# GRU of a dense stage: three PSUM banks in turn for the candidate product, one bank for the reset gate

**Profiler page.** How to read it: one execution, slowest core, us unless ns; L and a number is a source line. 1 busy time by engine, 2 the same in 40 slices (tenths; PEclk the granted TensorE clock), 3 DMA queues, 4 the chain that set the end, 5 groups by cost and what they waited for, 6 DMA issues and landing times. The chain is left out here.

```text
span 2696.3 us, 36503 instructions
## 1 busy us (share of the span) xinstructions
PE 2251.5 (84%) x7534; PEld 1230.1 (46%) x7534; DVE 1810.9 (67%) x3162; ACT 1360.2 (50%) x2429; POOL 1666.9 (62%) x1678
## 2 busy tenths in 40 slices
PE   6999999999999999999935555549996998688886
PEld 2444444444444444444423333326663665454544
DVE  4666565666666566566537777759995998566664
ACT  5766676776677677667612322215452444122222
POOL 3335665565666556565267777747765774666775
PEclk9999999999999999999966666669998999888888
DMA  3445554444434444444234434412221222111211
GB/s 118 128 120 114 110 130 121 119 129 118 123 116 132 119 121 127 119 124 118 89 88 115 117 109 114 114 44 54 56 54 37 61 56 51 41 43 47 50 48 43
DMA packets 263787, 251.74 MB, mean 93 GB/s; under 512 B 67112, under 2 KB 203329, under 8 KB 263738
## 3 DMA queue, kind: packets, MB, share of 16 engines
q1 hardware_dynamic: 203490, 206.22, 27.1%
q0 software_dynamic: 59200, 44.60, 7.6%
q10 hardware_dynamic: 1048, 0.40, 0.1%
HBM read 84.79 MB, written 166.80 MB: 93 GB/s over the span
## 5 line engine op out<-in xcount | busy, mean ns | idle before, releaser
L1439 PE MATMUL bank<-arena,Whh 128*128 128x500 f32 x1800 | 862.7, 600 | 46.4 <-DVE arena L981 29.8
L730 POOL TENSOR_TENSOR arena<-arena 128x500 f32<-128x500 f32 x300 | 373.4, 1245 | 484.1 <-ACT arena L1239 480.7
L1439 PEld LDWEIGHTS bank<-arena,Whh 128*128 128x128 f32 x1800 | 304.0, 191 | 430.6 <-DVE arena L981 243.2
L824 POOL DMA_INDIRECT work<-h_rows,row_stage x300 | 399.3, 1331 | 139.8 <-POOL row_stage L821 69.9
L966 DVE SCALAR_TENSOR_TENSOR bank<-bank,bias_h,arena 128x500 f32<-128x500 f32 x300 | 224.1, 747 | 334.4 <-PE bank L1439 294.3
L777 POOL DMA_INDIRECT arena<-h_rows,row_stage x200 | 255.5, 1278 | 94.4 <-issue 48.5
L1545 PE MATMUL bank<-work,Wet 128*128 128x500 f32 x600 | 274.4, 602 | 24.5 <-DVE work L1112 24.5
L1234 ACT ACTIVATE arena<-bank,bias_g 128x500 f32<-128x500 f32 x300 | 203.8, 679 | 144.1 <-PE bank L1439 144.1
L977 DVE SCALAR_TENSOR_TENSOR bank<-arena,bank 128x500 f32<-128x500 f32 x300 | 202.9, 676 | 40.4 <-ACT bank L1220 38.0
L1413 PEld LDWEIGHTS bank<-ident,arena 128*125 128x125 f32 x1200 | 174.4, 188 | 117.9 <-issue 116.6
L1239 ACT ACTIVATE arena<-bank,bias_g 128x500 f32<-128x500 f32 x300 | 204.4, 681 | 37.6 <-PE bank L1439 33.2
(11 more groups left out here) (183 smaller groups left out, 4106.3 us busy)
## 6 DMA issues: line engine op xcount, KB each, us to landing
h_rows<-arena SPq DMA_DIRECT2D x100, 448.0 KB
h_rows<-arena SPq DMA_DIRECT2D x200, 224.0 KB
arena<-in_x SPq DMA_DIRECT2D x100, 224.0 KB
out<-arena SPq DMA_DIRECT2D x100, 224.0 KB
h_rows<-work SPq DMA_DIRECT2D x75, 224.0 KB
work<-slot_type SPq DMA_DIRECT2D x25, 250.0 KB, 4.2
work<-slot_dst SPq DMA_DIRECT2D x24, 250.5 KB, 3.5
h_rows<-zero_rows SPq DMA_DIRECT2D x25, 224.0 KB
```

The costliest lines, as they stand in the source:

```text
L730: p.tensor_tensor(Keep[:, l % 2, :], Zg[:, l % 2, :], Fd[:, par * LANES + l, :] if s == 0 else Hd[:, l, :], ALU.mult).then_inc(d_keep, 1)
L824: p.indirect_dma_start(HG[:, b, j * D:(j + 1) * D], None, h_rows[t], bass.IndirectOffsetOnAxis(ap=row_stage[:, b, 0, j:j + 1], axis=0),).t ...
L1439: m.matmul(banks[3 * b + k][:, 0:T], Whh[:, k, :], state, start=True, stop=True).then_inc(d_mm, 1)
```

**Timings so far.**

- time, median of 3 runs: 2695.45 us (2695.34 to 2695.67)
- the profiled execution: 2698.1 us, span 2696.3 us
- TensorE matmul, busy: 2251.5 us (84%)
- TensorE weight load, busy: 1230.1 us (46%)
- VectorE, busy: 1810.9 us (67%)
- ScalarE, busy: 1360.2 us (50%)
- GpSimd, busy: 1666.9 us (62%)
- matmuls of line 1439, the units' three products: 1800, from 30.3 to 1337.8 us
- one group, 618.40 to 671.40 us: PE, VectorE, ScalarE, GpSimd busy: 50.44, 33.24, 37.36, 32.32 us of 53.00
- TensorE clock granted in that group: 1.00

**Reference program.**

```python
h = relu(layernorm(x));  x = x + attention_layer(h, edges)      # layer 0
h = relu(layernorm(x));  x = x + gated_graph_layer(h, edges)    # layer 1
# gated_graph_layer: 50000 nodes of width 128, 12500 edges
f = h
for _ in range(3):
    a = segment_sum(message_by_edge_type(h, src), dst)          # zero for nodes without edges
    r = sigmoid(a @ Wir + h @ Whr + b)
    z = sigmoid(a @ Wiz + h @ Whz + b)
    n = tanh(a @ Win + bi + r * (h @ Whn + bh))
    h = (1 - z) * n + z * h
out = sigmoid([h, f] @ iW + ib) * (h @ jW + jb)
```

**Change tried.** The reset gate gets one bank (0) for all lanes, z keeps two (1 and 2), and the candidate takes three (3 to 5) in turn by q. The waits follow: the candidate product of unit q waits for the new h of unit q-3, where it waited for that of q-2; the r product waits for the sigmoid of the unit just before, where it waited for that of two units before, and so in the readout.

```diff
--- before.py
+++ after.py
@@ -264,6 +264,9 @@
         hot = carve(12, T).bitcast(bf16).rearrange("p (b t) -> p b t", b=2)
 
         banks = [bank(f"bank{i}") for i in range(8)]
+
+
+        r_bank, z_banks, n_banks = banks[0][:, 0:T], [banks[1 + i][:, 0:T] for i in range(2)], [banks[3 + i][:, 0:T] for i in range(3)]
 
         weights_in = sem("weights_in")
         order_in = sem("order_in")
@@ -943,7 +946,7 @@
                     dve.wait_ge(d_gate, lane(g, l))
                     dve.wait_ge(d_mm, mm_count(g, STEPS, l, 1))
                     need(dve, d_o_turned, g * LANES + (l - 1))
-                    v.scalar_tensor_tensor(out=Qo[:, b, :], in0=banks[3 * b + 1][:, 0:T], scalar=jbias[:, 0:1],
+                    v.scalar_tensor_tensor(out=Qo[:, b, :], in0=z_banks[b], scalar=jbias[:, 0:1],
                                            in1=Gt[:, b, :], op0=ALU.add, op1=ALU.mult).then_inc(d_q, 1)
                     if l >= 1:
                         residual(g, par, l - 1)
@@ -963,7 +966,7 @@
                 b = l % 2
                 dve.wait_ge(d_mm, mm_count(g, s, l, 2))
                 dve.wait_ge(d_r, unit(g, s, l))
-                v.scalar_tensor_tensor(out=banks[3 * b + 2][:, 0:T], in0=banks[3 * b + 2][:, 0:T], scalar=bias_h[:, 2:3],
+                v.scalar_tensor_tensor(out=n_banks[q % 3], in0=n_banks[q % 3], scalar=bias_h[:, 2:3],
                                        in1=Rg[:, b, :], op0=ALU.add, op1=ALU.mult).then_inc(d_m, 1)
                 if q >= 1:
                     finish_unit(g, par, (q - 1) // LANES, (q - 1) % LANES)
@@ -973,7 +976,7 @@
 
                 dve.wait_ge(d_z, unit(g, s, l))
                 dve.wait_ge(d_n, unit(g, s, l))
-                n_bank = banks[3 * b + 2][:, 0:T]
+                n_bank = n_banks[(s * LANES + l) % 3]
                 v.scalar_tensor_tensor(out=n_bank, in0=Zg[:, b, :], scalar=1.0, in1=n_bank,
                                        op0=ALU.subtract, op1=ALU.mult).then_inc(d_take, 1)
                 dve.wait_ge(d_take, unit(g, s, l))
@@ -1231,12 +1234,12 @@
 
                 need(act, d_m, g * GU + (q - 1))
                 act.wait_ge(d_mm, mm_count(g, s, l, 0))
-                a.activation(Rg[:, b, :], banks[3 * b][:, 0:T], ACT.Sigmoid, bias=bias_g[:, 0:1]).then_inc(d_r, 1)
+                a.activation(Rg[:, b, :], r_bank, ACT.Sigmoid, bias=bias_g[:, 0:1]).then_inc(d_r, 1)
                 act.wait_ge(d_mm, mm_count(g, s, l, 1))
 
                 need(act, d_take, g * GU + (q - 1))
                 need(act, d_keep, g * GU + (q - 1))
-                a.activation(Zg[:, b, :], banks[3 * b + 1][:, 0:T], ACT.Sigmoid, bias=bias_g[:, 1:2]).then_inc(d_z, 1)
+                a.activation(Zg[:, b, :], z_banks[b], ACT.Sigmoid, bias=bias_g[:, 1:2]).then_inc(d_z, 1)
                 if q >= 1:
                     tanh_of(g, (q - 1) // LANES, (q - 1) % LANES)
 
@@ -1253,7 +1256,7 @@
                     b = l % 2
                     act.wait_ge(d_mm, mm_count(g, STEPS, l, 0))
                     need(act, d_q, g * LANES + (l - 1))
-                    a.activation(Gt[:, b, :], banks[3 * b][:, 0:T], ACT.Sigmoid, bias=ibias[:, 0:1]).then_inc(d_gate, 1)
+                    a.activation(Gt[:, b, :], r_bank, ACT.Sigmoid, bias=ibias[:, 0:1]).then_inc(d_gate, 1)
                     if l < 2 and not last:
                         feature_copy(g + 1, 1 - par, l + 2)
 
@@ -1430,13 +1433,18 @@
                             else:
                                 pe.wait_ge(d_h_copied, g * 8 + i)
                             turn_out(Hd[:, l, :]).then_inc(d_h_turned, 1)
-                        for k, (used, from_readout) in enumerate(((d_r, d_gate), (d_z, d_q), (d_h, d_h))):
-
-                            if q >= 2 or k == 2:
-                                need(pe, used, g * GU + (q - 1))
-                            else:
-                                need(pe, from_readout, g * LANES + (l - 1))
-                            m.matmul(banks[3 * b + k][:, 0:T], Whh[:, k, :], state, start=True, stop=True).then_inc(d_mm, 1)
+                        if q:
+                            pe.wait_ge(d_r, g * GU + q)
+                        else:
+                            need(pe, d_gate, g * LANES)
+                        m.matmul(r_bank, Whh[:, 0, :], state, start=True, stop=True).then_inc(d_mm, 1)
+                        if q >= 2:
+                            pe.wait_ge(d_z, g * GU + (q - 1))
+                        else:
+                            need(pe, d_q, g * LANES + (l - 1))
+                        m.matmul(z_banks[b], Whh[:, 1, :], state, start=True, stop=True).then_inc(d_mm, 1)
+                        need(pe, d_h, g * GU + (q - 2))
+                        m.matmul(n_banks[q % 3], Whh[:, 2, :], state, start=True, stop=True).then_inc(d_mm, 1)
                         if q == 0 and not (isinstance(g, int) and g == 0):
                             readout_rows(g - 1, LANES - 1)
                         if s == STEPS - 1 and l >= 2 and not last:
@@ -1444,17 +1452,17 @@
                 for l in range(LANES):
                     b = l % 2
                     pe.wait_ge(d_h, unit(g, STEPS - 1, l))
-                    if l >= 2:
-                        pe.wait_ge(d_gate, g * LANES + (l - 1))
+                    if l:
+                        pe.wait_ge(d_gate, g * LANES + l)
                     else:
-                        pe.wait_ge(d_r, g * GU + (GU - 1 + l))
-                    m.matmul(banks[3 * b][:, 0:T], Wi[:, 0, :], Hd[:, l, :], start=True, stop=False)
-                    m.matmul(banks[3 * b][:, 0:T], Wi[:, 1, :], Fd[:, par * LANES + l, :], start=False, stop=True).then_inc(d_mm, 1)
+                        pe.wait_ge(d_r, g * GU + GU)
+                    m.matmul(r_bank, Wi[:, 0, :], Hd[:, l, :], start=True, stop=False)
+                    m.matmul(r_bank, Wi[:, 1, :], Fd[:, par * LANES + l, :], start=False, stop=True).then_inc(d_mm, 1)
                     if l >= 2:
                         pe.wait_ge(d_q, g * LANES + (l - 1))
                     else:
                         pe.wait_ge(d_z, g * GU + (GU - 1 + l))
-                    m.matmul(banks[3 * b + 1][:, 0:T], Wj[:], Hd[:, l, :], start=True, stop=True).then_inc(d_mm, 1)
+                    m.matmul(z_banks[b], Wj[:], Hd[:, l, :], start=True, stop=True).then_inc(d_mm, 1)
                     if l < 2 and not last:
                         turn_in(g + 1, 1 - par, l + 2)
                     if l >= 1:
```

**Effect.** Run time went down by 1.8%.

The changed kernel took 2647.07 us (median of 4 runs, 2644.40 to 2649.06), beside 2695.39 us for the kernel before in the same comparison: a ratio of 0.9821, with a 95% interval of 0.9807 to 0.9834. It is 48.3 us faster. The forecast was 2638 us, with a range of 2620 to 2664 us.

The account below looks back on a forecast made before the run. The prediction took a ring through one candidate bank to bound the dense stage's units. 3.15 us won less 0.6 us lost, net 2.5 us a group, times 25, is 63 us, less a few: 2638 us, range 2620 to 2664 us.

Parts of the forecast that it names:

- the ring through the bank: Dense stage: the candidate product waits for h of two units before, 3.33 us a unit against 2.96 us of TensorE work.
- The gain in the units: Dense stage, units 2 to 8: three candidate banks end the wait for h, saving 3.15 us in a group.
- the units without transposes: Units 2 and 3: up to 0.81 us saved each, estimated 0.8 and 0.5 us as VectorE's statistics begin there.
- five times 0.37 us: Units 4 to 8, where transposes stand: about 0.37 us saved per unit, from 3.33 us to 2.96 us.
- GpSimd's statistics: They feed the normalization and may move less; one reason to take a few us off the 63 us total.
- The stretch paced by ScalarE: Normalization and what follows, 594.99 to 609.10 us: ScalarE runs without a pause, nothing won inside, it only starts earlier.
- The cost of the one r bank: Readout: lane 1's product must wait for lane 0's gate sigmoid, 0.6 us lost; elsewhere other products cover the r sigmoid.
- the strongest way to be slower: ScalarE reads r late: 16 r products wait 0.3 us more each, 4.8 us a group, about 2737 us; slower 0.05.

**Why the prediction was right, and which terms were off.**

In what follows a unit is one step of one lane: the products r, z and the candidate on TensorE, and the operations behind them. A group has twelve units, 0 to 11, then a readout of its four lanes, and the normalization of the next group's rows begins beside unit 8.

**The main cause is one wait.** Before the change the candidate product of a unit waited until VectorE had written the h of two units before, because that unit's candidate still lay in the bank; TensorE's weight load sat idle for 273.0 us on it, over 302 waits. With a third bank 2.1 us are left, a unit takes 2.96 us where it took 3.33 us, and the time fell from 2695.4 to 2647.1 us. With the old wait put back and the three banks kept, the 0.91 us pauses returned and the kernel took 2714.3 us, 67 us more than the changed one. So the prediction was right that the ring through the bank (a product, the operations that work on it there, and the next product into the same bank) set the pace of the units, and that three banks end it.

The 273.0 us are far more than the 48.3 us won. In an ordinary unit the wait and the two weight loads behind it took 0.91 + 0.30 = 1.21 us, and the two loads, each with its 0.23 us of issue, now take 2 x (0.23 + 0.19) = 0.84 us, so the wait cost 0.37 us there; and in the last units of a group, where the wait of 0.91 us stood too, nothing was won, as ScalarE sets the pace there.

The Trainium skill, Perfetto Trace Analysis, section Optimization Strategy, says that the same gap repeating for a stretch, on the engine that should be saturated, can mean that there isn't enough SBUF or PSUM for the next tile. The trace agrees: 0.91 us ahead of unit after unit, gone with one more bank.

**The gain in the units was sized right, in part by luck.** The prediction added 0.8 and 0.5 us for the units without transposes and five times 0.37 us, 3.15 us in a group. At the r sigmoid of unit 8 the traces have 25.86 us from the group's first r sigmoid before and 22.75 us after, 3.11 us less. Two of its parts were off and cancelled: the second of the units without transposes saved 0.81 us, not 0.5, and only four of the others saved 0.37 us by then.

**GpSimd's chain was left out of the group's sum.** The prediction expected that the normalization of the next group would start earlier by all that the units saved, and mentioned GpSimd's statistics only as one reason to take a few us off the total. GpSimd starts its chain behind unit 6 and ends in a shift that ScalarE needs. Before the change the shift was there 0.46 us ahead of the normalization (594.53 and 594.99 us). Unit 6 saved only 2.37 us (its r sigmoid stood 19.21 us after the group's first before, 16.84 us after), and the shift moved by as much. So it came last: the normalization moved by 2.80 us, not by 3.11 us, and waited 0.22 us for it. With the chain's power to -1/2, 2.94 us long, replaced by a multiplication, the wait was gone and a group took 50.14 us in place of 50.43 us. The step cost 0.3 us in a group, which makes an estimate of 7 us for the 24 groups that have a next one; in that run three groups took longer for a reason that is not shown, and all 24 together took 3.3 us less.

**The stretch paced by ScalarE behaved as forecast.** From the first normalization to the gate sigmoid of lane 0 it took 14.11 us before and 14.12 us after, with no idle time of ScalarE between; nothing was won inside it, and all of it came earlier.

**The cost of the one r bank was found in the right place and sized a little low.** That bank serves the reset gate of every unit and, in the readout, the output gate of every lane. Forecast were 0.6 us in a group, in the readout, where lane 1's product must wait for lane 0's gate sigmoid (609.83 - 609.29 is 0.54 us, rounded up); measured were 0.74 us. The forecast counted to the end of that sigmoid. The product followed 0.15 us after that end (586.37 to 586.52), and from its start to the gate sigmoid of lane 1 it took 1.95 us, where it took 1.89 us. A run that gave the gate product of lanes 1 and 3 another bank, with the rest of the change as it is, took 2631.75 us, 15.3 us less, and a group of it 49.68 us, so its group saved the whole 0.75 us. Lane 0's product waits now as well, for the r sigmoid of unit 11 (0.57 us of idle weight load at 582.16 us), but inside the stretch that ScalarE paces, which did not get longer. In the units the r bank costs nothing: the r product lists no wait for ScalarE, and with the old wait put back the units up to the r sigmoid of unit 8 took 25.84 us, beside 25.86 us before. That rules out the strongest way to be slower, in which every r product would have waited 0.3 us for its sigmoid.

**The sum.** Forecast were 2.55 us in a group, measured 2.04 us: 0.35 us less in the units' stretch, most of it GpSimd's, and 0.14 us more in the readout. To the start of the last group that made 48.7 us (1301.44 to 1252.70), the last group added 3.5 us, and the dense stage ended 52.3 us earlier, against a forecast of 57 us. The median time fell by 48.3 us, 4 us less than that. The two profiled executions lie on opposite sides of their medians: the one before took 2698.1 us, 2.7 us more than its median, and the one after 2644.40 us, 2.7 us less. Which stage differs in the other executions is not known, as they left no trace.

**What to carry to other kernels.**

When a buffer is held from a product through a long chain of other engines, count the work of the whole ring against the producer's own work in a unit: here 3.33 us against 2.96 us said both that a third bank would help and by how much, in the units that the ring paced. Take the bank from the value that is read soonest, and look at every place where that bank is used, also in the rarer stretch: the r bank cost nothing in twelve units and 0.74 us in one readout. Then look for the side chain that has little slack, and for the unit it hangs on: here GpSimd's shift had 0.46 us, hung on unit 6, which saved 2.37 us, and came last where the units up to the normalization saved 3.11 us.

**What the runs showed beside that.**

With VectorE's statistics of the next group's rows asked for one unit earlier, they waited 2.73 us for these rows in one group and 54.3 us in all, GpSimd's chain got ahead of a z * h that ScalarE needs, and the kernel took 2671.2 us, 24 us more. In an ordinary group of the kernel before (619.63 to 672.12 us), VectorE never waits for these rows, so its waits do not show how little slack the load has.

The code behind the dense stage is the same in all kernels, and its granted clock was 0.82 to 0.83 there; yet from GpSimd's first instruction of it to the end of the span it took 1336.8 to 1344.1 us over six traces (1340.3 before, 1338.8 with the change, 1336.8 with the wait put back, 1344.1 with the second gate bank, 1340.1 with the statistics earlier, 1340.2 with GpSimd's power left out). A change that is worth less than some 7 us is better read from the period of the stage it acts on than from one whole time.
